# Attention outputs divided by the softmax sums after the value product, with the reciprocals carried through DRAM

## Chip, cores and metric

One Trainium2 chip, 8 cores, one program. Each core holds half of the queries of one of four batch rows in the end (`OWN_TILES`), and computes layer 0 for the whole row. The metric is device microseconds of the slowest core. Engines: PE (TensorE), DVE (VectorE), ACT (ScalarE), POOL (GpSimd), SP (SyncE, which here only issues transfers).

## What is computed

Two layers of x + s * silu(f), s an attention and f a feed-forward, both on the layer-normed x (4 x 512 x 256). Cut to the attention of layer 0:

```python
q = concat([q_nope, rope(q_pe)]); k = concat([k_nope, rope(k_pe)])   # 16 heads
scores = einsum('bhqd,bhkd->bhqk', q, k) * scale                     # causal mask
attn = softmax(scores, axis=-1)
out = einsum('bhqk,bhkd->bhqd', attn, v)
s = out.reshape(b, s, H * HD) @ Wo
```

Layer 1 is the same in latent form, with RMS norms. Its feed-forward takes its weights from a table of 16 values by index (`lut[idx]`).

## The kernel before

The kernel runs six stages one after the other: `start`, `heads` of layer 0, `experts`, `between`, `heads` of layer 1, `finish`. The change lies in `heads`.

`heads` works in 8 pairs p of two heads h = 2p+e. It loops over the heads; each engine has its own program, and semaphores tie them. All in the order of the engine's text:

- PE, head h: scores of the query tiles into PSUM (`scores`: 4 tiles of 128 queries that see 1 to 4 key tiles in layer 0, 2 tiles with 2 and 4 key tiles in layer 1); in odd heads the weight fold of pair p+2 (layer 0); in even heads the projections of the next pair (`queries`, `keys`) and the value product of pair p-2 (`values`, into the one bank `o_ps`, both heads stacked over the partitions, 64 each); the transposes of head h-2 (`turn`).
- ACT: `exps` (exponentials with their row sums in `SM`), copies of the projections, the high parts of the fold, `copy_turned` (the transposed probabilities out of PSUM), in odd heads `out_high(p-2)` ahead of these copies, `lut_high`.
- DVE: `maxes` (row maxima), `normalise(h-1)`: reciprocals of the sums and then one `tensor_scalar` for each query tile, in place on the probabilities `PR`; the low parts of the fold, the rotary products of the next pair (`turns`), selection and preparation of table chunks (`lut_select`, `lut_prepare`), and at an odd head's end `out_low(p-2)`, which releases `o_ps` (`o_copied`).
- POOL: the rest of the rotary embedding of the next pair (`turns`: a product and two sums for each kind), `lut_low` and `lut_leaves`, eight `tensor_scalar` of 128x288 for each chunk.
- SP: stages the weights of pairs 2 to 7 of layer 0 as their buffers come free, then loads the first experts.

Pairs 2 to 6 in layer 0 and 1 to 6 in layer 1 carry one table chunk each: DVE prepares its bits (`lut_prepare`), POOL makes the leaves, DVE selects once in the next even head (`FIRST_LEVEL`, 1152 elements) and twice in the next odd head (`LATER_LEVELS`), ACT takes the high part, POOL the low part, which frees the one leaf buffer.

Products in reduced precision (`matmul3`) need each operand as a high and a low part, so an output leaves `o_ps` as `outs.hi` (ACT) and as `outs.lo` = `o_ps` - `outs.hi` (DVE). `PR` has three heads' room (`BACK`), `t_ps` two banks.

## Time and profile before

| | us |
|---|---|
| median of 3 runs | 466.2 |
| lowest, highest | 463.76, 466.58 |
| span of the profiled execution, slowest core | 462.8 |
| spans of the 8 cores | 455.7 to 462.8 |

| stage of the profiled execution | from, to (us) |
|---|---|
| `heads` of layer 0 | 28 to 194 |
| `experts` and `between` | 195 to 342 |
| `heads` of layer 1 | 342 to 439 |
| `finish` | 440 to 463 |

How to read the rows further down: "busy" leaves out waits and the issuing of transfers; a matmul's end is modelled; a bracket gives the idle time before an instruction and what ended it; "x4" means that four instructions of one line are merged, with the first's shape.

### The profile page before, as it was taken

Reading aid. Unit: us, or ns where it says so; the run is one execution under the profiler, and the core shown is the slowest. Engines: PE = TensorE matmul, PEld = TensorE weight load, DVE = VectorE, ACT = ScalarE, POOL = GpSimd, SP = SyncE. Lnnn points to the kernel's source line nnn. Section 1 sums busy time; section 2 is a strip of 40 time slices with the busy share of each in tenths; the row PEclk is TensorE's granted clock in tenths of the full one; section 3 lists DMA queues with packets and bytes.
Section 4 is the critical chain, followed back from the end, with each engine's and each line's share of the span. In section 5 each row is a group of like instructions: output and inputs, shape, how many; then the busy total and the mean of one; then the engine's idle time right before and its main releaser. Section 6 shows DMA issues by size and latency. Waiting matters only on the chain. (4 is left out here: it accounts for less than half of the span.)

```text
span 462.8 us, 5886 instructions; the slowest of 8 cores (455.7 to 462.8 us)
## 1 busy us (share of the span) xinstructions
PE 348.4 (75%) x1758; PEld 249.6 (54%) x1758; DVE 319.7 (69%) x663; ACT 216.0 (47%) x537; POOL 223.4 (48%) x253
## 2 busy tenths in 40 slices
PE   5764596986977967699977797696768866666596
PEld 3632364653554534387655675475646644444396
DVE  2641897799899997106898989575844888886322
ACT  2541255645655545507363635345534555553341
POOL 1324632666967971035868672130302877774000
PEclk9887888999898969999999899855958999997899
DMA  7140101103300000053354523044000000000000
GB/s 191 64 125 2 40 18 58 40 18 86 121 14 1 13 14 13 2 182 92 111 200 65 199 61 116 1 132 149 5 1 0 1 13 13 15 13 1 0 2 23
DMA packets 14719, 25.68 MB, mean 55 GB/s; under 512 B 2640, under 2 KB 8152, under 8 KB 14560
## 3 DMA queue, kind: packets, MB, share of 16 engines
q1 hardware_dynamic: 12672, 23.24, 16.9%
q10 hardware_dynamic: 2016, 2.07, 1.5%
q8 instruction: 14, 0.23, 0.2%
q14 instruction: 17, 0.14, 0.1%
HBM read 25.02 MB, written 0.28 MB: 55 GB/s over the span
## 5 line engine op out<-in xcount | busy, mean ns | idle before, releaser
L291 POOL TENSOR_SCALAR all_lut_leaf<-all_lut_bit,all_lut_steps,all_lut_table 128x288 f32<-128x288 int32 x128 | 82.1, 656 | 30.3 <-DVE all_lut_bits L282 26.3
L846 ACT ACTIVATE hd_probs<-hd_s_ps,hd_negmax 128x128 f32<-128x128 f32 (+2 forms) x96 | 51.8, 543 | 67.0 <-DVE hd_negmax L900 66.6
L900 DVE TENSOR_REDUCE hd_negmax<-hd_s_ps 128x1 f32<-128x128 f32 (+2 forms) x96 | 45.6, 501 | 27.4 <-PE hd_s_ps L781 15.8
L305 DVE COPY_PREDICATED all_lut_leaf<-all_lut_bits,all_lut_leaf 128x1152 f32<-128x1152 uint8 (+2 forms) x48 | 56.5, 1176 | 3.4 <-POOL all_lut_leaf L291 2.7
L790 PE MATMUL hd_t_ps<-all_identity,hd_probs 128*128 128x128 f32 x256 | 40.9, 283 | 14.8 <-ACT hd_probsT L852 14.4
L908 DVE TENSOR_SCALAR hd_probs<-hd_probs,hd_inv_sums 128x128 f32<-128x128 f32 (+2 forms) x96 | 50.3, 578 | 1.1
L790 PEld LDWEIGHTS hd_t_ps<-all_identity,hd_probs 128*128 128x128 f32 x256 | 28.6, 143 | 32.9 <-DVE hd_probs L908 18.4
L324 POOL TENSOR_TENSOR all_lut_weights_lo<-all_lut_leaf,all_lut_weights_hi 128x288 fp32r<-128x288 f32 x16 | 12.7, 795 | 59.4 <-ACT all_lut_weights_hi L316 59.4
L779 PE MATMUL hd_s_ps<-at0i_KE,hd_QE 128*128 128x128 f32 (+3 forms) x64 | 29.8, 583 | 15.2 <-POOL at0i_KO L958 7.9
L953 POOL TENSOR_TENSOR hd_RS<-hd_RS,at0i_sin 128x512 f32<-128x512 f32 x16 | 21.3, 1332 | 40.4 <-DVE hd_RS L895 39.2
L852 ACT ACTIVATE hd_probsT<-hd_t_ps 128x128 f32<-128x128 f32 (+1 forms) x64 | 25.9, 444 | 22.7 <-PE hd_t_ps L790 22.4
L798 PE MATMUL hd_o_ps<-hd_probsT,at0i_V 128*64 128x512 f32 (+3 forms) x128 | 22.1, 495 | 6.9 <-DVE head_outputs L912 6.2
L316 ACT ACTIVATE all_lut_weights_hi<-all_lut_leaf 128x288 fp32r<-128x288 f32 x16 | 7.1, 444 | 41.3 <-DVE all_lut_leaf L305 40.2
L1179 DVE SCALAR_TENSOR_TENSOR moe_UL<-moe_up_ps,moe_b_up,moe_UH 128x512 fp32r<-128x512 f32 x16 | 11.2, 741 | 21.0 <-ACT moe_UH L1132 21.0
L798 PE MATMUL hd_o_ps<-probsT,at_V 128*64 128x128 f32 (+1 forms) x128 | 14.8, 381 | 14.4 <-DVE head_outputs L912 13.7
L779 PEld LDWEIGHTS hd_s_ps<-at0i_KE,hd_QE 128*128 128x128 f32 x64 | 13.7, 254 | 19.6 <-issue 18.0
L779 PE MATMUL hd_s_ps<-at_KE,hd_QE 128*128 128x256 f32 (+1 forms) x32 | 14.1, 525 | 13.4 <-POOL hd_QO L958 13.3
L1050 POOL TENSOR_TENSOR moe_lo_up<-at_moe_raw_up,moe_hi_up 128x512 fp32r<-128x512 f32 x8 | 10.2, 1279 | 26.1 <-ACT moe_hi_up L1126 26.1
L779 PE MATMUL hd_s_ps<-at0i_KO,hd_QO 128*128 128x128 f32 (+3 forms) x64 | 21.8, 450 | 0.0
L958 POOL TENSOR_TENSOR hd_QE<-all_gate,hd_RS 64x512 f32<-64x512 f32 (+1 forms) x16 | 21.2, 1325 | 1.3
L798 PEld LDWEIGHTS hd_o_ps<-hd_probsT,at0i_V 128*64 128x64 f32 x128 | 10.7, 153 | 19.5 <-issue 15.6
L852 ACT ACTIVATE probsT<-hd_t_ps 128x256 f32<-128x256 f32 (+1 forms) x32 | 15.0, 494 | 11.8 <-PE hd_t_ps L790 11.8
(303 smaller groups left out, 991.3 us busy)
## 6 DMA issues: line engine op xcount, KB each, us to landing
weights_to_fold<-in_fold SPq DMA_DIRECT2D x8, 640.0 KB, 4.8
at0i_stage_fold<-in_fold SPq DMA_DIRECT2D x8, 448.0 KB, 3.8
at_moe_raw_up<-in_w_up SPq DMA_DIRECT2D x8, 256.0 KB, 5.0
at_moe_raw_gate<-in_w_gate SPq DMA_DIRECT2D x8, 256.0 KB, 4.7
at_moe_raw_down<-in_w_down SPq DMA_DIRECT2D x8, 256.0 KB, 3.8
all_lut_index<-in_index ACTq DMA_DIRECT2D x14, 144.0 KB, 2.2
at0i_stage_plain<-in_plain SPq DMA_DIRECT2D x8, 192.0 KB, 3.2
moe_prob_b<-probs SPq DMA_DIRECT2D x1, 1024.0 KB, 7.6
```

The costliest lines, as they stand in the source:

```text
L291: nc.gpsimd.tensor_scalar(g["leaf"][:, i, :], g["bit0"][:], g["steps"][:, i:i + 1], g["table"][:, 2 * i:2 * i + 1], ALU.mult, ALU.add).the ...
L305: nc.vector.copy_predicated(at[:, :, 0, :], mask, at[:, :, gap, :]).then_inc(lut.level_done, 1)
L324: nc.gpsimd.tensor_tensor(g["LL"][:, cols], g["leaf"][:, 0, :], plain(g["LH"][:, cols]), ALU.subtract).then_inc(lut.lo, 1)
L779: nc.tensor.matmul(out, q[:, p % 2, i * P:(i + 1) * P], kk[:, p % st.kbuf, 0:SEES[i] * P], start=True, stop=False)
L790: mm = nc.tensor.transpose(t_ps[i % 2][:, j * P:(j + 1) * P], PR[:, h % BACK, starts[i] + j, :], ident[:])
L798: mm = nc.tensor.matmul(o_ps[e * LAT:(e + 1) * LAT, FIRST[j] * P:NQ], st.V[:, j, :], PT[:, e, j, FIRST[j] * P:NQ], start=j == 0, stop=j == ...
L846: nc.scalar.activation(PR[:, h % BACK, starts[i]:starts[i + 1], :], score(h, i).rearrange("p (j n) -> p j n", j=SEES[i]), ACT.Exp, bias=NM ...
L852: nc.scalar.activation(PT[:, h % 2, 0:SEES[i], i * P:(i + 1) * P], t_ps[i % 2][:, 0:SEES[i] * P].rearrange("p (j n) -> p j n", j=SEES[i]), ...
L900: nc.vector.tensor_reduce(NM[:, h % BACK, i:i + 1], score(h, i), AX.X, ALU.max, negate=True).then_inc(s.max_done, 1)
L908: nc.vector.tensor_scalar(tile, tile, RC[:, h % BACK, i:i + 1], None, ALU.mult).then_inc(s.norm_done, 1)
L953: nc.gpsimd.tensor_tensor(RS[:, r % 2, 0:cols], RS[:, r % 2, 0:cols], sin[:], ALU.mult).then_inc(s.rp_mult, 1)
L958: nc.gpsimd.tensor_tensor(dst, RM[rows, r % 2, 0:cols], RS[rows, r % 2, 0:cols], ALU.add).then_inc(s.rp_done, 1)
```

## The change

The probabilities of heads 0 to 13 are no longer scaled. DVE still takes the reciprocals (`invert`); SP writes those of a pair to DRAM (128 partitions x 2 heads x tiles, as single 4-byte values in query order) and reads them back twice, each head's row spread over 64 partitions of the place where `outs.hi` of that pair will go (`spread_to`). DVE multiplies `o_ps` by them as it leaves PSUM (`out_scaled`, in the place of `out_low`) into the place of `outs.lo`, which releases `o_ps`. ACT makes the high part from there (`out_high(p-3)`, now in even heads), POOL the low part (`out_low(p-3)`). The last pair is scaled as before and leaves `o_ps` as before.

```diff
+        "UNSPLIT0": at("head_outputs0_unsplit", outs, F32, 0), "UNSPLIT1": at("head_outputs1_unsplit", 2 * PAIRS * OWN, F32, 0),
...
-        NM, SM, RC = (k.sb(n, [P, BACK, TILES]) for n in ("negmax", "sums", "inv_sums"))
+        NM, SM = (k.sb(n, [P, BACK, TILES]) for n in ("negmax", "sums"))
+        RC = k.sb("inv_sums", [P, 2, 2, TILES])
+        unsplit = halves(g[f"UNSPLIT{layer}"], NQ)
+        spread_to, scaled = (lambda p: unsplit.hi[:, p, :]), (lambda p: unsplit.lo[:, p, :])
+        inv_dram = nc.dram_tensor(f"inv_sums{layer}", [PAIRS, 2, NQ], F32, kind="Internal").ap()
```

On SP (the staging of one pair is now a function `stage`, and the expert loads stand inside the loop at p = 4):

```diff
+            def spread_inverses(p):
+                sp.wait_ge(s.inv_done, 2 * (p + 1))
+                sp.dma_start(inv_dram[p].rearrange("e (i q) -> q e i", i=TILES), RC[:, p % 2],
+                             allow_slow_non_contiguous=True).then_inc(s.inv_stored, 16)
+                sp.wait_ge(s.inv_stored, 16 * (p + 1))
+                for e in range(2):
+                    sp.dma_start(spread_to(p)[e * LAT:(e + 1) * LAT, :],
+                                 inv_dram[p, e:e + 1].to_broadcast([LAT, NQ])).then_inc(spread[p % 2], 16)
...
             if layer == 0:
-                for p in range(FOLDED, PAIRS):
...
+                stage(2)
+                stage(3)
+            for p in range(PAIRS - 1):
+                if layer == 0 and p + 4 < PAIRS:
+                    stage(p + 4)
+                if layer == 0 and p == 4:
...
+                spread_inverses(p)
```

On PE:

```diff
             def turn(h, i):
-                pe.wait_ge(s.norm_done, TILES * h + i + 1)
+                if h < HEADS - 2:
+                    pe.wait_ge(s.exp_done, TILES * h + i + 1)
+                else:
+                    pe.wait_ge(s.norm_done, TILES * (h - (HEADS - 2)) + i + 1)
```

On ACT:

```diff
             def out_high(p):
-                act.wait_ge(s.o_ready, p + 1)
-                nc.scalar.activation(st.outs.hi[:, p, :], o_ps[:], ACT.Copy).then_inc(s.o_hi, 1)
+                if p < PAIRS - 1:
+                    act.wait_ge(s.o_copied, p + 1)
+                    nc.scalar.activation(st.outs.hi[:, p, :], scaled(p), ACT.Copy).then_inc(s.o_hi, 1)
+                else:
...
-                if e == 1 and p >= 2:
-                    out_high(p - 2)
+                if e == 0 and p >= 3:
+                    out_high(p - 3)
...
-            out_high(PAIRS - 2)
+            out_high(PAIRS - 3)
             for h in (HEADS - 2, HEADS - 1):
                 for i in range(TILES):
                     copy_turned(h, i)
+            out_high(PAIRS - 2)
             out_high(PAIRS - 1)
```

On DVE:

```diff
+            def invert(h):
+                p, e = divmod(h, 2)
+                dve.wait_ge(s.exp_done, TILES * (h + 1))
+                wait(dve, s.inv_stored, 16 * (p - 1))
+                nc.vector.reciprocal(RC[:, p % 2, e, :], SM[:, h % BACK, :]).then_inc(s.inv_done, 1)
...
+            def out_scaled(p):
+                dve.wait_ge(s.o_ready, p + 1)
+                dve.wait_ge(spread[p % 2], 32 * (p // 2 + 1))
+                nc.vector.tensor_tensor(scaled(p), o_ps[:], spread_to(p), ALU.mult).then_inc(s.o_copied, 1)
...
-                    normalise(h - 1)
+                    (normalise if h - 1 >= HEADS - 2 else invert)(h - 1)
...
-                    out_low(p - 2)
+                    out_scaled(p - 2)
...
-            for p in (PAIRS - 2, PAIRS - 1):
-                out_low(p)
+            out_scaled(PAIRS - 2)
+            out_low(PAIRS - 1)
```

On POOL:

```diff
+            def out_low(p):
+                pool.wait_ge(s.o_hi, p + 1)
+                nc.gpsimd.tensor_tensor(st.outs.lo[:, p, :], scaled(p), plain(st.outs.hi[:, p, :]), ALU.subtract)
...
                 pool.wait_ge(s.rp_done, 2 * NK * min(p + 2, PAIRS))
+                if p >= 3:
+                    out_low(p - 3)
...
+            out_low(PAIRS - 3)
+            out_low(PAIRS - 2)
```

## Rows read from the trace of the kernel before

**Rows 1.** The page, busy time, share of the span and instructions of each engine.

```profile
PE 348.4 (75%) x1758; PEld 249.6 (54%) x1758; DVE 319.7 (69%) x663; ACT 216.0 (47%) x537; POOL 223.4 (48%) x253
```

**Rows 2.** Busy time by stretches, one pair of layer 0 and one of layer 1.

```profile
133.99:152.55 18.56, 15.52 (x78) 9.83 (x78) 18.16 (x39) 10.31 (x32) 14.44 (x16) 0.91 0.03 9
...
385.30:396.60 11.30, 7.68 (x52) 5.52 (x52) 9.79 (x24) 5.68 (x16) 8.79 (x13) 1.00 0.05 15
```

**Rows 3.** Timeline of DVE, layer 0: start, length, line, operation [idle before <-releaser].

```profile
88.67 2.56 DVE L908 TENSOR_SCALAR hd_probs<-hd_probs,hd_inv_sums 128x128 f32<-128x128 f32 x4
...
98.30 1.27 DVE L908 TENSOR_SCALAR hd_probs<-hd_probs,hd_inv_sums 128x128 f32<-128x128 f32 x4
...
135.18 1.79 DVE L908 TENSOR_SCALAR hd_probs<-hd_probs,hd_inv_sums 128x128 f32<-128x128 f32 x4
...
140.33 1.92 DVE L305 COPY_PREDICATED all_lut_leaf<-all_lut_bits,all_lut_leaf 128x1152 f32<-128x1152 uint8 x1
...
143.33 4.39 DVE L908 TENSOR_SCALAR hd_probs<-hd_probs,hd_inv_sums 128x128 f32<-128x128 f32 x4
...
148.17 0.54 DVE L387 TENSOR_TENSOR at0i_plain_lo<-at0i_stage_plain,at0i_plain_hi 128x384 fp32r<-128x384 f32 x1
148.64 1.31 DVE L305 COPY_PREDICATED all_lut_leaf<-all_lut_bits,all_lut_leaf 128x576 f32<-128x576 uint8 x2
```

**Rows 4.** Groups of DVE's instructions by shape, 143 to 148 us: busy us, mean ns.

```profile
L908 DVE TENSOR_SCALAR hd_probs<-hd_probs,hd_inv_sums 128x384 f32<-128x384 f32 x1 | 1.5, 1490 | 0.0
```

**Rows 5.** Timeline of POOL, layer 0.

```profile
132.02 0.79 POOL L324 TENSOR_TENSOR all_lut_weights_lo<-all_lut_leaf,all_lut_weights_hi 128x288 fp32r<-128x288 f32 x1 [3.47 <-ACT all_lut_weights_hi L316]
...
141.01 2.33 POOL L958 TENSOR_TENSOR hd_QO<-all_gate,hd_RS 64x512 f32<-64x512 f32 x1
...
146.17 1.26 POOL L958 TENSOR_TENSOR at0i_KO<-all_gate,hd_RS 64x512 f32<-64x512 f32 x1
150.57 0.81 POOL L324 TENSOR_TENSOR all_lut_weights_lo<-all_lut_leaf,all_lut_weights_hi 128x288 fp32r<-128x288 f32 x1 [3.13 <-ACT all_lut_weights_hi L316]
...
169.10 4.95 POOL L291 TENSOR_SCALAR all_lut_leaf<-all_lut_bit,all_lut_steps,all_lut_table 128x288 f32<-128x288 int32 x8 [0.20 <-DVE all_lut_bits L282]
```

**Rows 6.** Timeline of PE, layer 0.

```profile
134.21 2.37 PE L798 MATMUL hd_o_ps<-hd_probsT,at0i_V 128*64 128x512 f32 x16 [1.85 <-DVE head_outputs L912]
...
170.29 4.47 PE L798 MATMUL hd_o_ps<-hd_probsT,at0i_V 128*64 128x512 f32 x16 [0.79 <-DVE head_outputs L912]
```

**Rows 7.** Timeline of DVE, layer 1.

```profile
378.82 1.96 DVE L305 COPY_PREDICATED all_lut_leaf<-all_lut_bits,all_lut_leaf 128x1152 f32<-128x1152 uint8 x1 [0.31 <-POOL all_lut_leaf L291]
...
381.19 1.22 DVE L908 TENSOR_SCALAR hd_probs<-hd_probs,hd_inv_sums 128x256 f32<-128x256 f32 x2
382.33 1.33 DVE L305 COPY_PREDICATED all_lut_leaf<-all_lut_bits,all_lut_leaf 128x576 f32<-128x576 uint8 x2
```

**Rows 8.** Timeline of POOL, layer 1.

```profile
373.99 4.79 POOL L291 TENSOR_SCALAR all_lut_leaf<-all_lut_bit,all_lut_steps,all_lut_table 128x288 f32<-128x288 int32 x8 [0.20 <-DVE all_lut_bits L282]
...
379.56 1.78 POOL L958 TENSOR_TENSOR hd_QE<-all_gate,hd_RS 64x256 f32<-64x256 f32 x1
381.41 0.72 POOL L958 TENSOR_TENSOR hd_QO<-all_gate,hd_RS 64x256 f32<-64x256 f32 x1
...
385.27 4.79 POOL L291 TENSOR_SCALAR all_lut_leaf<-all_lut_bit,all_lut_steps,all_lut_table 128x288 f32<-128x288 int32 x8 [0.20 <-DVE all_lut_bits L282]
```

**Rows 9.** Timeline of DVE and ACT at the end of layer 0's heads.

```profile
171.06 0.16 DVE L904 RECIPROCAL hd_inv_sums<-hd_sums 128x4 f32<-128x4 f32 x1
...
176.80 1.45 DVE L305 COPY_PREDICATED all_lut_leaf<-all_lut_bits,all_lut_leaf 128x1152 f32<-128x1152 uint8 x1
...
185.58 0.60 ACT L857 ACTIVATE head_outputs<-hd_o_ps 128x512 fp32r<-128x512 f32 x1 [1.93 <-PE hd_o_ps L798]
```

**Rows 10.** Transfers by line: KB each, median us to landing.

```profile
at0i_stage_plain<-in_plain SPq DMA_DIRECT2D x8, 192.0 KB, 3.2
```

**Rows 11.** Waits of SP's queue: us in total, times, longest.

```profile
SPq L1020 <- DMA probs<-moe_probT: 1.6, 1, 1.6
```

More of the change, by code:

```diff
@@ L703, in heads @@
         s = k.named("qn_ready qn_copied rp_ready rp_read rp_mult rp_done s_ready max_done exp_done inv_done norm_done "
-                    "t_ready t_copied o_ready o_hi o_copied")
+                    "t_ready t_copied o_ready o_copied o_hi inv_stored")
+        spread = [k.sem(f"inv_spread{i}") for i in range(2)]
         if layer == 0:
@@ L722, in _, with stage @@
         def _(sp):
-            if layer == 0:
-                for p in range(FOLDED, PAIRS):
-                    wait(sp, folds.sem.wvo_ready, p - 3)
-                    stage_fold(sp, a, g, staged, p)
-                    wait(sp, folds.sem.plain_lo_done, p - 3)
-                    stage_plain(sp, a, g, staged, p)
-                for e in range(2):
-                    for n in KINDS:
-                        load_expert(sp, a, moe, n, e)
+            def stage(p):
+                wait(sp, folds.sem.wvo_ready, p - 3)
+                stage_fold(sp, a, g, staged, p)
+                wait(sp, folds.sem.plain_lo_done, p - 3)
+                stage_plain(sp, a, g, staged, p)
+            def spread_inverses(p):
[6 more added lines that the diff above has]
+                                 inv_dram[p, e:e + 1].to_broadcast([LAT, NQ])).then_inc(spread[p % 2], 16)
+            if layer == 0:
+                stage(2)
[4 more added lines that the diff above has]
+                if layer == 0 and p == 4:
+                    for e in range(2):
+                        for n in KINDS:
+                            load_expert(sp, a, moe, n, e)
+                spread_inverses(p)
         @block.tensor
@@ L855, in out_high @@
             def out_high(p):
-                act.wait_ge(s.o_ready, p + 1)
-                nc.scalar.activation(st.outs.hi[:, p, :], o_ps[:], ACT.Copy).then_inc(s.o_hi, 1)
+                if p < PAIRS - 1:
+                    act.wait_ge(s.o_copied, p + 1)
+                    nc.scalar.activation(st.outs.hi[:, p, :], scaled(p), ACT.Copy).then_inc(s.o_hi, 1)
+                else:
+                    act.wait_ge(s.o_ready, p + 1)
+                    nc.scalar.activation(st.outs.hi[:, p, :], o_ps[:], ACT.Copy).then_inc(s.o_hi, 1)
             queries(0)
```

8 lines of the change are left out of this document (4 added, 4 removed).

## The prediction, made before the changed kernel was run

> **What bounds the kernel now.** I read the page first. VectorE (DVE) is busy 69% of the span and TensorE (PE) 75%, and no engine is full over the whole of it [rows 1], so a share of busy time settles nothing. The busy time by stretches shows that the two attention stages differ. In layer 0 a pair of heads that carries a table chunk takes 18.56 us, and DVE is busy 18.16 of them [rows 2]: there DVE is the bound. In layer 1 a pair takes 11.28 us and DVE is busy 9.8 [rows 2]: there it is not full. So I followed the timelines of DVE, GpSimd (POOL) and PE through one pair of each.
>
> Layer 0: DVE does the scalings of head 9 (1.79 us) and of head 10 (4.39), end to end with its other work [rows 3]. The scaling is dear because of its company: one 128x384 scaling takes 1490 ns while POOL works on the rotary products [rows 4], where all four of head 5 took 1.27 us while POOL rested [rows 3]. POOL starts a cycle with the chunk's low part at 132.02 and ends its last rotary product at 146.17+1.26 = 147.43, 15.4 us later, then rests until 150.57 [rows 5]. PE waits 1.85 us for DVE to free `o_ps` [rows 6].
>
> Layer 1: a loop through the table runs POOL leaves 373.99 to 378.78, DVE first selection 378.82 to 380.78, one maximum, reciprocal, scaling (1.22), later selections to 383.66, ACT high part, POOL low part, next leaves at 385.27 [rows 7, 8]. 385.27-373.99 = 11.28 is exactly the pair's time: this loop is the bound, and the scaling is one link of it.
>
> **The change, part by part.** A pair is two heads; what is said of one holds for each that carries a chunk.
>
> (a) Scaling removed for heads 0 to 13. In the layer-0 pair it is 6.17 us of 18.16 on DVE [rows 2, 3], leaving 12.0. The unscaled transposes wait for `exp_done`, earlier than before. The reciprocals stay.
>
> (b) `out_scaled` on DVE takes the place of `out_low` on DVE. Both read one 128x512 PSUM tile and one SBUF tile; `out_low` took 0.67 us [rows 3]. Cost 0. It frees `o_ps` alone, without ACT's copy first. ACT's `out_high` (0.60 [rows 9]) moves from the odd head, where it stood between the exponentials and the copies for which PE waits, to the even head, where PE is busy with projections; that is 0.5 off the path.
>
> (c) `out_low` goes to POOL, reading two SBUF tiles of 128x512. No such row exists. The nearest are POOL's rotary sum, which reads two SBUF tiles of 64x512 in 1.26 us, and the low part of a chunk, 128x288 in 0.79 [rows 5]; 512 columns by the latter's rate are 1.40. I take 1.27 and the usual 0.08 between two, 1.35 per pair (bounds 1.26 and 1.40, 0.2 us in all). In layer 1 it is half as wide: 0.80, from the 0.72 of a 64x256 sum [rows 8].
>
> (d) The transfers. SP writes 1024 separate 4-byte values per pair (512 in layer 1), waits, and issues two broadcasts of 64 partitions. Nothing like the scattered write is in the trace. Bounds: below, the 16 KB store of probabilities, for which SP waited 1.6 us [rows 11]; above, I allow three times that, 5. The broadcasts move 256 KB; staging 192 KB took 3.2 [rows 10]. So 5 to 8 us in all, and I take 5.5. The reciprocals of pair p are ready early in pair p+1 and `out_scaled(p)` runs at the end of pair p+2, nearly two pairs later, over 30 us in layer 0 and about 19 in layer 1. Cost 0, hidden by these pairs' scores. Behind the waiting SP stand the staging of pair p+5, which must itself wait for a fold in the odd head that follows, and the expert loads, which start some 8 us later than at present but are wanted only after the stage. At the stage's end the cover is shorter, see the rivals.
>
> **What bounds layer 0 next.** DVE has 12.0 us of work; PE is busy 15.5 of the 18.56 [rows 2]. POOL has 15.4+1.35 = 16.8. Of the 15.4, 1.06 is the rotary sum that took 2.33 instead of 1.27 while DVE ran the first selection [rows 3, 5]; that stays. But POOL's rest, 147.43 to 150.57, is where the later selections (1.31 [rows 3]) and the low part of the plain weights (0.54 [rows 3]) now run unhurt. With POOL busy nearly all the time they fall on its sums. Bounds for that: below, 0 (they hit a gap); above, all of selections, low part and chunk preparation, 3.1. The first selection cost POOL 1.06 of its 1.9; I take 0.8. POOL's cycle is 17.6, against 18.56: 0.96 gained per pair. Three such pairs lie between the scores of head 8 and those of head 14: **2.9 us** (bounds: with a cycle of 15.7, neither meeting, 8.4; the other bound is the slower rival).
>
> Before that, in the pair of heads 6 and 7, DVE comes late to head 6's maxima behind head 4's scaling of 2.56 us [rows 3] and the router; 1.6 us of it returns (ACT's fold then ends last), and 0.8 more by (b) and head 5's scaling. **2.4 us** (bounds 1.0 and 3.5). Heads 0 to 3 wait for the router's chains and for ACT: 0.
>
> In head 14 PE again waited for `o_ps` and then ran the value products in 4.47 us, at the lower clock, against 2.37 [rows 6]; so the last maximum was late and the first selection began at 176.80 [rows 9], though POOL's leaves had ended at 169.10+4.95 = 174.05 [rows 5]. With `o_ps` free in time the selection follows the leaves: at most 2.75 us; I take 2.3, for the clock may stay low. At the stage's end ACT's copies no longer wait behind `out_high` of pair 6 at 185.58 [rows 9]: 0.5. **2.8 us** (0.5 to 5, the far end with the products at 2.37).
>
> **Layer 1.** Start: the scaling of head 2, of the same two tiles as the one of 1.22 [rows 7], stands on DVE right before the preparation that releases the first leaves: **1.1**. Loop: without the scaling the link from reciprocal to later selections shortens by 1.14 (its 1.22 less the overlap of neighbouring instructions), to 10.14. POOL's own cycle: from the leaves' start to the last sum's end 382.13-373.99 = 8.14 [rows 8], plus 0.80, plus 0.99 for the low part and the step to the leaves (as 132.02 to 133.01 in layer 0) = 9.9, just under it. The later selections now end up beside POOL's last sum and its `out_low`; estimate 0.45 for the meeting. 10.6 against 11.28, 0.7 in each of five pairs: **3.5** (0 to 5.7). End: copies without `out_high` before them 0.4, and a shorter PE pause before pair 5's value products 0.5: **0.9** (0.4 to 2).
>
> **Sum.** 2.4+2.9+2.8+1.1+3.5+0.9 = 13.6. The profiled execution spans 462.8 us, so 449.2 by its own time. The median of the three runs shown is 466.2, 3.4 above that span, and the gain is the same: 466.2-13.6 = **452.6 us**, 2.9% faster.
>
> **The rivals.** The measurement can tell about 1% (4.7 us) from no change.
>
> Forecast, gains of 8 to 20 us: 0.55, its own range 446 to 458.
>
> Port meetings eat most. DVE and POOL slow each other wherever both work on SBUF; POOL's cycle in layer 0 stays near 18.3 and the loop in layer 1 near 11. For: rows 4. Left are 2.4, 1, 1.1, 1 and little else, about 5: **461 us**, 0.17.
>
> More than forecast. DVE's selections hit POOL's gaps and the clock stays high with a busier PE: POOL's cycle 15.7 to 16.8, layer 1 at 10.14, tail 5: about 23 us, **443**, 0.15. Against: POOL has few gaps left.
>
> Slower: POOL becomes a longer bound than DVE was. If the whole 3.1 us of DVE's two-operand and conversion work is lost to POOL, its layer-0 cycle is 16.8+3.1 = 19.9, 1.35 above now, over four pairs 5.4; in layer 1 8.14+0.80+0.99+2.6 = 12.5, 1.25 above, over five pairs 6.2; the tail gains nothing. 11.6-2.4-1.1-0.9 = +7: **473 us**. It decides from a POOL cycle above 18.56. For: the 2.33 and 1.78 sums [rows 5, 8]. Against: in the stretch of the dear scalings POOL's sums kept their 1.26 [rows 5], and only DVE lost. 0.07. The Trainium skill (SBUF — State Buffer, "Who interferes with whom") says that a DVE instruction with two SBUF inputs or in a two-port mode and a POOL instruction exclude each other for the whole instruction, which gives this case. The rotary sum beside the selection agrees with it; POOL's undisturbed sums beside the scalings show that the loss can be almost all on one side.
>
> Late reciprocals. At the end of layer 0 the reciprocals of head 13 are ready at 171.2 [rows 9] and `out_scaled` of pair 6 can run from 185.5 (where ACT's `out_high` began [rows 9]): 14 us, 11 with a shorter tail; in layer 1 much the same. If write and broadcasts take longer, each microsecond costs one, twice. Transfers of 17 us would give 452.6+2x6 = **465 us**. 0.04. The Trainium skill (DMA: Bandwidth & Descriptors, "Specifications") says that pieces under 512 B make the DMA engine read, modify and write; no row here shows its price for 4-byte pieces.
>
> That nothing happens, because the removed scaling was hidden, is excluded in layer 0 by DVE's 98% and is inside the second case for layer 1 (the last 0.02).
>
> **How the numbers follow.** Faster by over 1% (under 461.5): forecast 0.55, more 0.15, half of the second case 0.08: 0.78. Slower: 0.08. Same: 0.14. The range leaves out the slower case, part of the late one and the far ends of "more": 444 to 461.
>
> **What would show it.** Right: DVE busy near 12 us of a layer-0 pair of 17.6; POOL without a rest over 1 us there; values no longer waiting for DVE; layer-1 leaves 10.6 apart; SP's wait for the store under 5 us and no wait of `out_scaled` for a transfer. Wrong: a pair near 18.5 with POOL full, leaves 11.3 apart, or DVE idle until the broadcast lands.

## The result, and the profile after

The changed kernel takes **557.3 us** (median of 4, 556.4 to 559.4) beside 465.6 for the kernel before: ratio 1.200, 95% interval 1.196 to 1.204. The prediction was 452.6. Its profiled execution spans 554.6 us, 91.8 more than before. Medians here and below are of all executions of a kernel; ratios and intervals leave out those in which one half of the chip ran slow at a lower clock.

The page's busy times, for [rows 1]:

```profile
PE 365.6 (66%) x1758; PEld 261.5 (47%) x1758; DVE 284.0 (51%) x579; ACT 217.1 (39%) x537; POOL 233.8 (42%) x267
```

DVE lost 36 us of work: the scalings of 14 heads are gone. So the time is not work but waiting. The waits of the engines (us in total, times, longest):

```profile
PE hd_o_ps L826 <- DVE head_outputs_unsplit L954: 99.1, 12, 17.9
...
DVE head_outputs_unsplit L954 <- DMA head_outputs_unsplit<-inv_sums: 76.0, 10, 13.3
```

and those of SP's queue:

```profile
SPq L744 <- DMA inv_sums<-hd_inv_sums: 215.7, 12, 23.5
```

Read from the second fence up: SP waits 215.7 us in 12 waits for its own small stores (L740 writes the reciprocals, L744 is the broadcast behind the wait); DVE's scaled copy (L954) waits for the broadcasts; PE's value products wait for DVE to free `o_ps`. [rows 11] had a wait of 1.6 for the nearest store of before.

The timeline of SP in `heads` of layer 1 (start, length, line, operation):

```profile
442.18 0.57 SPq L740 DMA_DIRECT2D inv_sums<-hd_inv_sums  x1
460.13 1.07 SPq L744 DMA_DIRECT2D head_outputs_unsplit<-inv_sums  x2
461.25 0.57 SPq L740 DMA_DIRECT2D inv_sums<-hd_inv_sums  x1
478.74 1.07 SPq L744 DMA_DIRECT2D head_outputs_unsplit<-inv_sums  x2
479.86 0.57 SPq L740 DMA_DIRECT2D inv_sums<-hd_inv_sums  x1
499.99 3.31 SPq L744 DMA_DIRECT2D head_outputs_unsplit<-inv_sums  x2
503.35 0.57 SPq L740 DMA_DIRECT2D inv_sums<-hd_inv_sums  x1
522.13 1.07 SPq L744 DMA_DIRECT2D head_outputs_unsplit<-inv_sums  x2
```

and DVE's scaled copies there (the bracket: idle before, and what ended it):

```profile
471.93 0.42 DVE L954 TENSOR_TENSOR head_outputs_unsplit<-hd_o_ps,head_outputs_unsplit 128x256 f32<-128x256 f32 x1 [8.24 <-DMA head_outputs_unsplit<-inv_sums]
...
491.55 0.42 DVE L954 TENSOR_TENSOR head_outputs_unsplit<-hd_o_ps,head_outputs_unsplit 128x256 f32<-128x256 f32 x1 [9.17 <-DMA head_outputs_unsplit<-inv_sums]
...
525.27 0.42 DVE L954 TENSOR_TENSOR head_outputs_unsplit<-hd_o_ps,head_outputs_unsplit 128x256 f32<-128x256 f32 x1 [7.31 <-DMA head_outputs_unsplit<-inv_sums]
```

A store of 2 KB keeps SP for 17.5 to 20.1 us (461.25 to 478.74, 479.86 to 499.99). SP writes, waits and broadcasts one pair after the other, so no pair can be shorter than this: broadcasts are 18.6 to 22.1 us apart, where a pair took 11.28 [rows 2]. And a broadcast with the next store behind it (460.13) is only there at 471.93, 11.8 us later, while the last one, with nothing behind it (522.13), is there at 525.27, 3.1 us later.

The moving is not what takes long. The busy share of the 16 DMA engines and what they moved, in 40 slices of 188 to 208 us (layer 0, 0.5 us each; a store is issued at 188.01 and SP's wait for it ends at 207.49):

```profile
DMA  0049339675300000000000000000000000000000
GB/s 0 0 16 49 86 53 174 123 151 67 106 2 0 0 0 0 0 0 0 0 0 0 0 0 0 0 0 0 0 0 0 0 0 0 0 0 0 0 0 0
```

After 194 us nothing moves, and the completion comes 13.5 us later. The Trainium skill (DMA: Bandwidth & Descriptors, "Anatomy of one DMA — SWDGE (gpsimd) path") says of a DMA issued by GpSimd that its semaphore is written only once the last byte is confirmed in the target memory, and quotes that this can be surprisingly long in HBM. The store here is issued by SP; its 13.5 us between the last movement and the semaphore are in line with that.

Where the 91.8 us lie, by the first rotary shuffle of DVE and the last `out_low` of each stage. After (the same lines of before are at 31.75, 193.56, 345.42 and 438.64 in its timeline):

```profile
29.39 0.73 DVE L928 STREAM_SHUFFLE hd_RS<-hd_fold_ps 128x512 f32<-128x512 f32 x1
...
218.69 0.69 DVE L958 TENSOR_TENSOR head_outputs<-hd_o_ps,head_outputs 128x512 fp32r<-128x512 f32 x1 [5.35 <-ACT head_outputs L889]
...
372.24 0.44 DVE L928 STREAM_SHUFFLE hd_RS<-hd_pj_ps 128x256 f32<-128x256 f32 x1
...
528.54 0.42 DVE L958 TENSOR_TENSOR head_outputs<-hd_o_ps,head_outputs 128x256 fp32r<-128x256 f32 x1 [2.85 <-ACT head_outputs L889]
```

Layer 0's heads took 161.8 us and take 189.3 (+27.5); layer 1's took 93.2 and take 156.3 (+63.1); the rest adds 1.2. Layer 1 suffers more because its pair is the shorter one against the same 18 to 22 us. The starved PE (busy 65 of the 141 us from 384 to 525) also loses clock there: 0.72 of full speed in the mean of that stretch, against 1.00 in [rows 2].

### The profile page after: what moved, and what is told of

Read it like the earlier page. It is cut to its first block and busy times, and to the rows that moved or that the text cites. A ratio compares the mean times of both kernels' runs of the same rounds, so it can differ in the third digit from the quotient of the medians.

```text
span 554.6 us, 5896 instructions; the slowest of 8 cores (543.4 to 554.6 us)
## 1 busy us (share of the span) xinstructions
PE 365.6 (66%) x1758; PEld 261.5 (47%) x1758; DVE 284.0 (51%) x579; ACT 217.1 (39%) x537; POOL 233.8 (42%) x267
## 5 line engine op out<-in xcount | busy, mean ns | idle before, releaser
L307 DVE COPY_PREDICATED all_lut_leaf<-all_lut_bits,all_lut_leaf 128x1152 f32<-128x1152 uint8 (+2 forms) x48 | 60.7, 1264 | 3.1 <-POOL all_lut_leaf L293 1.5
L826 PE MATMUL hd_o_ps<-probsT,at_V 128*64 128x128 f32 (+1 forms) x128 | 19.4, 470 | 63.1 <-DVE head_outputs_unsplit L954 63.1
L818 PE MATMUL hd_t_ps<-all_identity,hd_probs 128*128 128x128 f32 x256 | 44.0, 300 | 19.0 <-ACT hd_probsT L880 12.4
L826 PE MATMUL hd_o_ps<-hd_probsT,at0i_V 128*64 128x512 f32 (+3 forms) x128 | 26.2, 567 | 36.0 <-DVE head_outputs_unsplit L954 36.0
L818 PEld LDWEIGHTS hd_t_ps<-all_identity,hd_probs 128*128 128x128 f32 x256 | 30.7, 152 | 38.6 <-issue 31.9
L954 DVE TENSOR_TENSOR head_outputs_unsplit<-hd_o_ps,head_outputs_unsplit 128x512 f32<-128x512 f32 (+1 forms) x14 | 7.8, 554 | 76.0 <-DMA head_outputs_unsplit<-inv_sums 76.0
L826 PEld LDWEIGHTS hd_o_ps<-probsT,at_V 128*64 128x64 f32 x128 | 12.7, 195 | 68.7 <-issue 67.1
L999 POOL TENSOR_TENSOR hd_RS<-hd_RS,at0i_sin 128x512 f32<-128x512 f32 x16 | 23.4, 1462 | 41.6 <-DVE hd_RS L928 38.5
L1008 POOL TENSOR_TENSOR head_outputs<-head_outputs_unsplit,head_outputs 128x512 fp32r<-128x512 f32 (+1 forms) x14 | 14.9, 1067 | 61.3 <-ACT head_outputs L886 60.7
L804 PE MATMUL hd_s_ps<-at_KE,hd_QE 128*128 128x256 f32 (+1 forms) x32 | 16.1, 591 | 12.3 <-ACT hd_probs L874 7.8
L927 DVE TENSOR_TENSOR all_gate<-hd_fold_ps,at0i_cos 128x512 f32<-128x512 f32 x16 | 10.9, 683 | 22.8 <-PE hd_fold_ps L78 22.8
L1233 DVE SCALAR_TENSOR_TENSOR moe_UL<-moe_up_ps,moe_b_up,moe_UH 128x512 fp32r<-128x512 f32 x16 | 11.2, 742 | 22.1 <-ACT moe_UH L1186 22.1
```

The costliest lines, as they stand in the source:

```text
L307: nc.vector.copy_predicated(at[:, :, 0, :], mask, at[:, :, gap, :]).then_inc(lut.level_done, 1)
L804: nc.tensor.matmul(out, q[:, p % 2, i * P:(i + 1) * P], kk[:, p % st.kbuf, 0:SEES[i] * P], start=True, stop=False)
L818: mm = nc.tensor.transpose(t_ps[i % 2][:, j * P:(j + 1) * P], PR[:, h % BACK, starts[i] + j, :], ident[:])
L826: mm = nc.tensor.matmul(o_ps[e * LAT:(e + 1) * LAT, FIRST[j] * P:NQ], st.V[:, j, :], PT[:, e, j, FIRST[j] * P:NQ], start=j == 0, stop=j == ...
L999: nc.gpsimd.tensor_tensor(RS[:, r % 2, 0:cols], RS[:, r % 2, 0:cols], sin[:], ALU.mult).then_inc(s.rp_mult, 1)
L1008: nc.gpsimd.tensor_tensor(st.outs.lo[:, p, :], scaled(p), plain(st.outs.hi[:, p, :]), ALU.subtract)
```

## The experiments

Theory A: a store of single 4-byte values to DRAM completes late by itself, and that makes the broadcasts late. Theory B: the broadcasts, or the store only in their company, are the slow part. Theory C: the transfers matter little; the rearranged work costs.

### No transfers at all

```diff
-                sp.dma_start(inv_dram[p].rearrange("e (i q) -> q e i", i=TILES), RC[:, p % 2],
-                             allow_slow_non_contiguous=True).then_inc(s.inv_stored, 16)
-                sp.wait_ge(s.inv_stored, 16 * (p + 1))
-                for e in range(2):
-                    sp.dma_start(spread_to(p)[e * LAT:(e + 1) * LAT, :],
-                                 inv_dram[p, e:e + 1].to_broadcast([LAT, NQ])).then_inc(spread[p % 2], 16)
...
-                wait(dve, s.inv_stored, 16 * (p - 1))
...
-                dve.wait_ge(spread[p % 2], 32 * (p // 2 + 1))
-                nc.vector.tensor_tensor(scaled(p), o_ps[:], spread_to(p), ALU.mult).then_inc(s.o_copied, 1)
+                nc.vector.tensor_tensor(scaled(p), o_ps[:], st.cos[:, 0:NQ], ALU.mult).then_inc(s.o_copied, 1)
```

> This kernel keeps everything of the change on DVE, POOL, ScalarE and TensorE, and leaves the transfers out: no reciprocal is stored or broadcast, and the product is multiplied by a table of cosines that is in place from the start (so the head outputs have wrong sizes, and the time is what is read). Theory A (the transfers are late, the rest went as the prediction has it): about 452 us, 446 to 458, ratio to the kernel before 0.96 to 0.98, and no idle time ahead of the scaled copies put down to a DMA. Theory C (the rearranged work, with POOL's longer cycle and the meetings at the port, is what costs): over 500 us, most of the 92 us stay.

Measured: 457.1 us beside 464.9, ratio 0.988 (0.980 to 0.996). Theory C falls: with the transfers gone, the loss is gone. But it is 457, not 452; the 4.5 us missing are taken up with the prediction's own steps below.

### The stores alone

```diff
-                for e in range(2):
-                    sp.dma_start(spread_to(p)[e * LAT:(e + 1) * LAT, :],
-                                 inv_dram[p, e:e + 1].to_broadcast([LAT, NQ])).then_inc(spread[p % 2], 16)
...
-                dve.wait_ge(spread[p % 2], 32 * (p // 2 + 1))
-                nc.vector.tensor_tensor(scaled(p), o_ps[:], spread_to(p), ALU.mult).then_inc(s.o_copied, 1)
+                nc.vector.tensor_tensor(scaled(p), o_ps[:], st.cos[:, 0:NQ], ALU.mult).then_inc(s.o_copied, 1)
```

> The stores of the reciprocals stay (1024 pieces of 4 bytes a pair in layer 0, 512 in layer 1) and SP waits for each as before; the broadcasts are left out, and the product is multiplied by the table of cosines, so nothing but the reuse of the reciprocal buffer waits for a store. Theory A (a store of 4-byte pieces completes late by itself): SP's waits for inv_stored stay at 10 us or more in every pair, 12 or more in the median; the kernel is at 452 to 490, since only layer 1, whose pairs are shorter than a store, can be held by the buffer. Theory B (a store is slow only because the broadcast of 2 KB rows is ahead of it in the queue, or the broadcasts are the slow part): SP's waits fall to 5 us or less and the kernel is at 452.

Measured: 476.9 us, ratio 1.035 (1.017 to 1.053). SP's timeline in layer 0 (the line after each store is what SP did as soon as the wait was over):

```profile
60.00 0.38 SPq L739 DMA_DIRECT2D inv_sums<-hd_inv_sums  x1
72.77 0.33 SPq L394 DMA_DIRECT2D at0i_stage_fold<-in_fold  x1
...
78.50 0.38 SPq L739 DMA_DIRECT2D inv_sums<-hd_inv_sums  x1
96.50 0.33 SPq L394 DMA_DIRECT2D at0i_stage_fold<-in_fold  x1
...
97.35 0.43 SPq L739 DMA_DIRECT2D inv_sums<-hd_inv_sums  x1
113.44 0.33 SPq L394 DMA_DIRECT2D at0i_stage_fold<-in_fold  x1
...
114.29 0.43 SPq L739 DMA_DIRECT2D inv_sums<-hd_inv_sums  x1
132.10 0.33 SPq L670 DMA_DIRECT2D at_moe_raw_up<-in_w_up  x1
```

12.8, 18.0, 16.1 and 17.8 us with no broadcast anywhere: in layer 0 the store is slow by itself, which is theory A. In layer 1 its 512 pieces take less:

```profile
361.10 63.59 SPq L739 DMA_DIRECT2D inv_sums<-hd_inv_sums  x7
```

Seven stores are issued within 63.6 us, each only after the one before it has landed, so one takes at most 10.5 us in the mean (12.5 on the core where they are furthest apart; core 7 has a median of 9.7 us from issue to landing). The pairs of layer 1 stay at 10.3 to 11.2 us on the profiled core. In the changed kernel the same store kept SP for 17.5 to 20.1 us in the timeline above. (The first store of layer 1 there, which has no broadcast just ahead of it, took 8.0 to 8.4 us on four cores and 13.7 to 18.5 on the others.) So in layer 1, where most of the loss lies, the store alone makes up about half of its time there, and the rest appears only in the company of the broadcasts: that part of theory B stands.

The reason I gave for the kernel's time is only part of it. DVE waits for the reciprocals' buffer on four of the eight cores (0.8 to 6.7 us in all), but not on the profiled one. There it waits for the table indices, which ACT loads on its own queue:

```profile
DVE all_lut_bits L277 <- DMA all_lut_index<-in_index: 7.1, 2, 6.7
```

The `heads` of layer 0 take 164.1 us on the profiled core against 156.4 without transfers, and the one wait of 6.7 us lies in them. Layer 1 is 2.5 us longer (at a granted clock of 0.76 there against 0.90), the other stages 5.0; these were not traced.

### The broadcasts alone

```diff
-                sp.dma_start(inv_dram[p].rearrange("e (i q) -> q e i", i=TILES), RC[:, p % 2],
-                             allow_slow_non_contiguous=True).then_inc(s.inv_stored, 16)
-                sp.wait_ge(s.inv_stored, 16 * (p + 1))
+                if p == 0:
+                    sp.wait_ge(s.inv_done, 2)
+                    sp.dma_start(inv_dram.rearrange("p e q -> (p e) q"), st.cos[0:2 * PAIRS, 0:NQ]).then_inc(s.inv_stored, 16)
+                    sp.wait_ge(s.inv_stored, 16)
...
-                wait(dve, s.inv_stored, 16 * (p - 1))
```

> The broadcasts of every pair stay, at the same place in SP's order (after both reciprocals of the pair); the stores of 4-byte pieces are left out, and one store of whole rows of cosines in each layer gives the broadcasts something to read, so the sizes of the outputs are wrong. Theory A: a broadcast lands 3 to 6 us after issue, as the last one of each layer did (5.2 and 3.1 us), long ahead of its scaled copy; 450 to 458 us, ratio 0.965 to 0.985. Theory B (the broadcasts, 256 KB written a pair, are the slow part or are slow beside the staging): landings of 10 us and more stay, and the kernel is over 500.

Measured: 457.7 us, ratio 0.989 (0.981 to 0.998). From issue to landing a broadcast takes 2.9 and 2.6 us (median of a layer). Alone they cost nothing, so B falls as far as the broadcasts by themselves are meant. That store and broadcast lengthen each other is not excluded by either run alone; the layer-1 stores above (about 10 us alone, 17.5 to 20.1 together) say that they do.

### Fewer pieces, then the same pieces elsewhere

First the count: each partition's reciprocals as one piece, 128 pieces a store, values in another order.

```diff
-        inv_dram = nc.dram_tensor(f"inv_sums{layer}", [PAIRS, 2, NQ], F32, kind="Internal").ap()
+        inv_dram = nc.dram_tensor(f"inv_sums{layer}", [PAIRS, P, 2 * TILES], F32, kind="Internal").ap()
...
-                sp.dma_start(inv_dram[p].rearrange("e (i q) -> q e i", i=TILES), RC[:, p % 2],
-                             allow_slow_non_contiguous=True).then_inc(s.inv_stored, 16)
+                sp.dma_start(inv_dram[p], RC[:, p % 2].rearrange("p e i -> p (e i)")).then_inc(s.inv_stored, 16)
...
-                                 inv_dram[p, e:e + 1].to_broadcast([LAT, NQ])).then_inc(spread[p % 2], 16)
+                                 inv_dram[p].rearrange("(e q) x -> e (q x)", e=2)[e:e + 1].to_broadcast([LAT, NQ])).then_inc(spread[p % 2], 16)
```

> Store and broadcast both stay with the same bytes and the same waits; the store writes each partition's 8 (layer 1: 4) reciprocals as one piece of 32 (16) bytes, 128 pieces instead of 1024 (512). The values come back in another order, so the outputs are wrong; nothing else differs. Theory A with the count of pieces as its cause: the store's wait falls from 13 to 20 us to 5 or less, and the time to 450 to 460. Rival: what costs is any store to DRAM of pieces far below 512 bytes followed by a read, whatever their count: the wait stays over 10 us and the time over 520. Between the two, a wait of 7 to 9 us would leave the loop of SP under the 18 us of a pair in layer 0 but at the edge of the 11 us of layer 1: 455 to 475.

Measured: 457.7 us, ratio 0.990 (0.979 to 1.000), with store and broadcasts in place. The store lands in 1.4 us. But three things had changed at once: the count of pieces, their size, and how many of them fall near each other in DRAM. The stores alone (broadcasts left out as above), in three other layouts, tell these apart.

Eight-byte pieces, 512 of them:

```diff
-                sp.dma_start(inv_dram[p].rearrange("e (i q) -> q e i", i=TILES), RC[:, p % 2],
+                sp.dma_start(inv_dram[p].rearrange("e (a q b) -> q e a b", b=2, q=P), RC[:, p % 2].rearrange("q e (a b) -> q e a b", b=2),
```

> As the kernel with stores alone (no broadcasts; the product multiplied by a table of cosines, so the head outputs are wrong), with the reciprocals in another order in DRAM: two of one partition side by side, so 512 pieces of 8 bytes a pair in layer 0 where there were 1024 of 4. That kernel's SP was free again 12.8, 18.0, 16.1 and 17.8 us after the stores of layer 0. If the count of pieces sets the time of a store: 6.5 to 9 us. If it is that a piece is under some size, whatever the count: 13 to 18 as before. If it is that pieces of neighbouring partitions fall into the same stretch of DRAM: also less, about half, since each stretch holds half as many.

Four-byte pieces, 1024, each in 64 bytes of its own:

```diff
-        inv_dram = nc.dram_tensor(f"inv_sums{layer}", [PAIRS, 2, NQ], F32, kind="Internal").ap()
+        inv_dram = nc.dram_tensor(f"inv_sums{layer}", [PAIRS, 2, NQ, 16], F32, kind="Internal").ap()
...
-                sp.dma_start(inv_dram[p].rearrange("e (i q) -> q e i", i=TILES), RC[:, p % 2],
+                sp.dma_start(inv_dram[p, :, :, 0].rearrange("e (i q) -> q e i", i=TILES), RC[:, p % 2],
```

> As the kernel with stores alone, 1024 pieces of 4 bytes, but each goes to a 64-byte stretch of DRAM of its own (the rest of it stays unwritten). Count of pieces sets the time: 13 to 18 us a store as before, kernel 470 to 480 us. Pieces that share a stretch wait for one another: 5 us or less, kernel about 457 us.

Four-byte pieces, 1024, the 8 of a partition in 64 bytes of its own:

```diff
-        inv_dram = nc.dram_tensor(f"inv_sums{layer}", [PAIRS, 2, NQ], F32, kind="Internal").ap()
+        inv_dram = nc.dram_tensor(f"inv_sums{layer}", [PAIRS, P, 8, 2], F32, kind="Internal").ap()
...
-                sp.dma_start(inv_dram[p].rearrange("e (i q) -> q e i", i=TILES), RC[:, p % 2],
+                sp.dma_start(inv_dram[p, :, 0:2 * TILES, 0].rearrange("q (e i) -> q e i", i=TILES), RC[:, p % 2],
```

> As the kernel with stores alone, 1024 pieces of 4 bytes, but the 8 pieces of one partition (4 in layer 1) lie together in 64 bytes of their own, every second 4 bytes of them unwritten, so that no two partitions write into the same 64 bytes. Count of pieces sets the time: 13 to 18 us. Sharing between pieces of one partition is what costs: 13 to 18 us as well, where the kernel with a stretch per piece is fast. Sharing between different partitions is what costs: 5 us or less, about 457 us.

The rows of transfers by line (count, KB, median us from issue to landing; 4.0 KB is layer 0, 2.0 KB layer 1). Eight-byte pieces:

```profile
inv_sums<-hd_inv_sums SPq DMA_DIRECT2D x7, 4.0 KB, 7.0
inv_sums<-hd_inv_sums SPq DMA_DIRECT2D x7, 2.0 KB, 4.2
```

64 bytes for each piece:

```profile
inv_sums<-hd_inv_sums SPq DMA_DIRECT2D x7, 4.0 KB, 2.7
inv_sums<-hd_inv_sums SPq DMA_DIRECT2D x7, 2.0 KB, 1.9
```

64 bytes for each partition:

```profile
inv_sums<-hd_inv_sums SPq DMA_DIRECT2D x7, 4.0 KB, 8.6
inv_sums<-hd_inv_sums SPq DMA_DIRECT2D x7, 2.0 KB, 3.2
```

The second is the clean one. The same 1024 pieces of 4 bytes, from the same places in SBUF, in the same queue (both profiles count 25694 packets); only the addresses in DRAM are further apart, and 13 to 18 us become 2.7. So the 13 to 18 us come neither from the count nor from the size of the pieces, but from 16 of them lying close together, in each 64 bytes. The third shows that it does not need two partitions: 8 pieces of one partition in 64 bytes take 8.6, 4 of them (layer 1) 3.2. My expectation there allowed 13 to 18 or 5 and less; it is between, by how many share. Layer 1 has the same order at half the pieces: 1.9 us with one of 512 pieces in 64 bytes, 3.2 with 4, about 10 with 16.

These medians are of one core. Over the cores the 1024 pieces take 2.5 to 4.1 us with one in 64 bytes and 5.9 to 9.8 with eight, so that step is well clear of the spread. The count seems to matter in second place: with 8 to each 64 bytes, 1024 pieces take 8.6, 512 take 7.0 (4.0 to 7.4 over the cores) and 256 (eight-byte pieces, layer 1) 4.2 (3.4 to 6.2); these ranges overlap. Kernel times: 458.6 (0.988, 0.982 to 0.994), 460.1 (its two executions 456.8 and 463.4) and 456.8 us (0.984, 0.979 to 0.989), all near the kernel without transfers.

The Trainium skill (DMA: Bandwidth & Descriptors, "Specifications") has pieces under 512 bytes read, modified and written. All the 4-byte layouts fall under that rule, and in layer 0 they take from 2.7 to 18.0 us: the size of the piece alone does not set the cost here.

Is it 64 bytes, or a longer stretch? The third layout once more, with the partitions 512 bytes apart:

```diff
-        inv_dram = nc.dram_tensor(f"inv_sums{layer}", [PAIRS, P, 8, 2], F32, kind="Internal").ap()
+        inv_dram = nc.dram_tensor(f"inv_sums{layer}", [PAIRS, P, 128], F32, kind="Internal").ap()
...
-                sp.dma_start(inv_dram[p, :, 0:2 * TILES, 0].rearrange("q (e i) -> q e i", i=TILES), RC[:, p % 2],
+                sp.dma_start(inv_dram[p, :, 0:4 * TILES].rearrange("q (e i two) -> q e i two", i=TILES, two=2)[:, :, :, 0], RC[:, p % 2],
```

> As the kernel with stores alone whose partitions write 8 pieces of 4 bytes into 64 bytes of their own (8.6 us from issue to landing in layer 0, 3.2 in layer 1), but the 64 bytes of the partitions are 512 bytes apart in DRAM instead of 64. If what costs is the sharing of 64 bytes: again 8 to 9 us and 3 to 4. If the stretch that counts is 512 bytes (there 64 pieces shared one; here 8 do, as in the kernel with a stretch per piece, which landed in 2.7 and 1.9): 2 to 4 us in both layers. The kernel's time is 455 to 460 either way.

```profile
inv_sums<-hd_inv_sums SPq DMA_DIRECT2D x7, 4.0 KB, 7.9
inv_sums<-hd_inv_sums SPq DMA_DIRECT2D x7, 2.0 KB, 2.8
```

Almost as before (456.6 us, 0.983, 0.979 to 0.987). This layout and the fast one spread their 1024 pieces over the same 64 KB, and both put 8 pieces into each 512 bytes; yet one takes 7.9 us and the other 2.7. So neither the extent in DRAM nor a stretch of 512 bytes is the cause: how close the pieces lie within 64 bytes is. Lengths between were not tried (in the fast layout a 256-byte stretch held 4 pieces), nor any below 64.

### The change with its reciprocals in another order

If neighbours are to be kept apart, the 4 reciprocals of a partition and head can be one piece of 16 bytes, with 4 such in 64 bytes. The broadcast then brings each row in that order, and DVE puts it right by the way it reads:

```diff
-                sp.dma_start(inv_dram[p].rearrange("e (i q) -> q e i", i=TILES), RC[:, p % 2],
+                sp.dma_start(inv_dram[p].rearrange("e (q i) -> q e i", i=TILES), RC[:, p % 2],
...
-                nc.vector.tensor_tensor(scaled(p), o_ps[:], spread_to(p), ALU.mult).then_inc(s.o_copied, 1)
+                nc.vector.tensor_tensor(scaled(p).rearrange("p (i q) -> p i q", i=TILES), o_ps[:].rearrange("p (i q) -> p i q", i=TILES),
+                                        spread_to(p).rearrange("p (q i) -> p i q", i=TILES), ALU.mult).then_inc(s.o_copied, 1)
```

> The whole change with right values: the store keeps the 4 reciprocals of a partition and head together (256 pieces of 16 bytes in layer 0, 256 of 8 bytes in layer 1, for 1024 and 512 of 4), the broadcast copies the rows in that order, and the scaled copy on VectorE reads the row in steps of 4 (2) elements. Theory A by the count of pieces: the store's wait is 2 to 5 us in layer 0 (1.4 us for 128 pieces), under the pair's 18 and 11 us, nothing waits for it, and the time is that of the kernel without transfers, 455 to 459 us, ratio 0.98 to 0.995. If reading in steps makes the scaled copy twice as long, it is 0.65 us more a pair in layer 0 and 0.41 in layer 1: 459 to 464. If pieces under a size are what costs, whatever the count: over 500.

> The kernel that reads the reciprocals in place, unchanged, timed again for a narrower interval beside the kernel before: ratio 0.98 to 0.99, 456 to 459 us.

Measured: 457.9 us (ratio 0.986, 0.977 to 0.994), and again 458.8 us beside 464.4 (0.988, 0.984 to 0.991). One change of order turns 20% slower into 1.2% faster: this version beats both kernels. The groups of DVE's scaled copies (busy us, mean ns | idle before):

```profile
L954 DVE TENSOR_TENSOR head_outputs_unsplit<-hd_o_ps,head_outputs_unsplit 128x512 f32<-128x512 f32 x7 | 7.4, 1062 | 1.4 <-PE hd_o_ps L826 1.4
L954 DVE TENSOR_TENSOR head_outputs_unsplit<-hd_o_ps,head_outputs_unsplit 128x256 f32<-128x256 f32 x7 | 2.9, 411 | 0.5 <-PE hd_o_ps L826 0.5
```

They wait for no DMA any more. Reading in steps of 4 elements costs 1062 ns where the changed kernel took 685; in steps of 2 (layer 1) 411, nothing more than its 424. The margin in layer 1 is thin: its store still has 8 pieces in each 64 bytes, landed in 6.0 us in one profile and 3.0 in the other, and kept SP for up to 10.0 us, where the one-piece layout needed 1.4.

### The low part back on DVE

On the kernel above, `out_low` of pairs 0 to 6 moves from POOL to DVE, at the end of the even heads.

```diff
-                nc.gpsimd.tensor_tensor(st.outs.lo[:, p, :], scaled(p), plain(st.outs.hi[:, p, :]), ALU.subtract)
...
+                src = scaled(p) if p < PAIRS - 1 else o_ps[:]
+                nc.vector.tensor_tensor(st.outs.lo[:, p, :], src, plain(st.outs.hi[:, p, :]), ALU.subtract)
```

> The kernel that reads the reciprocals in place, with the low part of the outputs taken by VectorE at the end of the even heads instead of by GpSimd (right values). In that kernel POOL rests 2.2 us a pair of layer 0 ahead of the chunk's low part, for ScalarE's high part. If POOL's own cycle is the bound (the prediction's 17.6 with 1.35 of the low part in it): about 0.7 to 1.3 us less a pair, 3 to 6 in all, 452 to 455. If the bound is the chain from the leaves through VectorE's selections and ScalarE's high part, POOL just rests 1.3 longer: 456 to 460, no change.

Measured: 459.3 us, ratio 0.989 (0.986 to 0.991): no difference to 0.988. POOL's timeline in layer 0:

```profile
127.53 0.79 POOL L326 TENSOR_TENSOR all_lut_weights_lo<-all_lut_leaf,all_lut_weights_hi 128x288 fp32r<-128x288 f32 x1 [2.98 <-ACT all_lut_weights_hi L318]
...
145.55 0.79 POOL L326 TENSOR_TENSOR all_lut_weights_lo<-all_lut_leaf,all_lut_weights_hi 128x288 fp32r<-128x288 f32 x1 [2.97 <-ACT all_lut_weights_hi L318]
```

POOL has 1.35 us less to do per pair, and the pair takes 18.0 us all the same; POOL rests 3.0 for the chunk's high part. POOL's own work was not the bound. That DVE has the work instead may hide a small gain.

### A broadcast right behind a slow store

The slow layout of the changed kernel, but SP issues the broadcasts at once, from rows of cosines; it waits for a store only before the next one.

```diff
+                if p == 0:
+                    sp.dma_start(cos_dram.rearrange("p e q -> (p e) q"), st.cos[0:2 * PAIRS, 0:NQ]).then_inc(s.cos_stored, 16)
+                    sp.wait_ge(s.cos_stored, 16)
+                wait(sp, s.inv_stored, 16 * p)
                 sp.dma_start(inv_dram[p].rearrange("e (i q) -> q e i", i=TILES), RC[:, p % 2],
...
-                sp.wait_ge(s.inv_stored, 16 * (p + 1))
...
-                                 inv_dram[p, e:e + 1].to_broadcast([LAT, NQ])).then_inc(spread[p % 2], 16)
+                                 cos_dram[p, e:e + 1].to_broadcast([LAT, NQ])).then_inc(spread[p % 2], 16)
```

> The stores of the changed kernel (1024 and 512 values of 4 bytes, 16 of them in each 64 bytes), with the broadcasts issued right behind each without waiting for it; they read rows of cosines stored at the start, so the outputs have wrong sizes. SP waits for a store only before it issues the next one. If a broadcast is late only because SP waits for the store before it issues it: the broadcasts land 3 to 5 us after issue, well before their scaled copies, and the time is that of the kernel with stores alone, 470 to 480 us. If a slow store also holds back what is moved on the same queue (in the changed kernel broadcasts followed by a store landed 12 to 14 us after issue, the last one of a stage 5.2 and 3.1): the broadcasts land with the store or later, 12 us and more; the scaled copies of layer 1, whose pairs are shorter, wait for a DMA, and the time is 480 to 530 us.

Measured: 507.6 us (500.6 to 508.1) beside 464.4. The cores of the profiled execution span from 460.0 to 506.3 us, so this time is rough. Transfers by line:

```profile
all_lut_index<-in_index ACTq DMA_DIRECT2D x14, 144.0 KB, 8.8
...
head_outputs_unsplit<-cos_rows SPq DMA_DIRECT2D x14, 128.0 KB, 18.4
...
head_outputs_unsplit<-cos_rows SPq DMA_DIRECT2D x14, 64.0 KB, 18.1
```

The same broadcasts land 18.4 and 18.1 us after issue, which alone took 2.9 and 2.6. So a broadcast is late in two ways in the changed kernel: it is issued late, and then it is held back by the next store. The table indices, which ACT issues on its own queue, are held as well: 8.8 us against 2.1 in the kernel without transfers and 7.7 with the stores alone. The cost is not confined to the queue of the store, and here DVE waits longer for the indices than for the broadcasts:

```profile
DVE all_lut_bits L277 <- DMA all_lut_index<-in_index: 34.0, 4, 13.5
...
DVE head_outputs_unsplit L958 <- DMA head_outputs_unsplit<-cos_rows: 18.5, 3, 8.5
```

So the time of this run is not the price of late broadcasts alone. In the changed kernel DVE has no such wait for the indices in `heads`.

## Why the prediction was wrong

**The step that failed** is (d): the scattered write "Bounds: below, ... 1.6 us; above, I allow three times that, 5", hence "5 to 8 us in all, and I take 5.5 ... Cost 0, hidden". The store alone took 12.8 to 18.0 us in layer 0, about ten times the row it was taken from [rows 11], and about 10 in layer 1; in the changed kernel a store of layer 1 took 17.5 to 20.1, and with its broadcast about 30 (442.18 to 471.93). The term that was put at 0 measured about 100 us (557.3 against 457.1 without transfers). The row of [rows 11] is a store of whole rows; nothing in it bore on 16 single values in each 64 bytes, and a factor of three on a row of another kind is no bound.

The second half of the step was the form of the sum. I compared a latency (5.5) with a cover (over 30 and about 19 us) once. But SP's store, wait and broadcast are a loop, once per pair, and a loop is compared with the pair. In layer 1 the broadcasts come 20.7 us apart in the mean of the six steps (the last three run from 460.13 to 522.13), against 11.28: 9.4 lost in each, some 56 of the 63.1 us, and no cover helps. The prediction had sized the broadcasts by the 3.2 us of the staging [rows 10], and alone they do take 2.9 and 2.6; what it left out is that store and broadcast delay each other. The rival "late reciprocals" had the right mechanism at the wrong place: it charged each microsecond "twice", at the stage ends, and gave 465 for 17 us of transfers. The waits of the copies begin in mid-stage (the copies of pairs 3 on in layer 0).

**What is left with the transfers harmless** can be held against the sum of 13.6. Kernel without transfers, DVE:

```profile
31.73 0.73 DVE L921 STREAM_SHUFFLE hd_RS<-hd_fold_ps 128x512 f32<-128x512 f32 x1
...
188.18 0.69 DVE L949 TENSOR_TENSOR head_outputs<-hd_o_ps,head_outputs 128x512 fp32r<-128x512 f32 x1 [6.96 <-ACT head_outputs L882]
...
339.82 0.44 DVE L921 STREAM_SHUFFLE hd_RS<-hd_pj_ps 128x256 f32<-128x256 f32 x1
...
429.63 0.42 DVE L949 TENSOR_TENSOR head_outputs<-hd_o_ps,head_outputs 128x256 fp32r<-128x256 f32 x1 [5.09 <-ACT head_outputs L882]
```

The stretches run from the first to the last of these lines of each stage, cut at the shuffles in between (99.99 and 152.67 in layer 0, 102.12 and 157.66 before; 358.54 in layer 1, 365.79 before):

| term | predicted | measured |
|---|---|---|
| layer 0, up to the three pairs | 2.4 | 70.4 - 68.3 = 2.1 |
| layer 0, three pairs | 2.9 | 55.5 - 52.7 = 2.9 |
| layer 0, end | 2.8 | 35.9 - 35.5 = 0.4 |
| layer 1, start | 1.1 | 20.4 - 18.7 = 1.7 |
| layer 1, loop and end | 4.4 | 72.9 - 71.1 = 1.8 |

8.9 by these stretches, 7.8 by the medians (464.9 to 457.1): the second case ("port meetings", 461) and the forecast were about equally near.

- (a) The scaling left, but DVE's work fell less than "leaving 12.0": 42.6 us in the three pairs, 14.2 each. Other instructions grew in its place. In the kernel without transfers:

```profile
141.38 1.29 DVE L389 TENSOR_TENSOR at0i_plain_lo<-at0i_stage_plain,at0i_plain_hi 128x384 fp32r<-128x384 f32 x1
142.59 2.38 DVE L307 COPY_PREDICATED all_lut_leaf<-all_lut_bits,all_lut_leaf 128x576 f32<-128x576 uint8 x2
```

[rows 3] has 0.54 and 1.31 for them, in POOL's rest; here POOL's sums and its `out_low` run from 139.66 to 143.79 with pauses under 0.1 us. The prediction had named this meeting, but had put its price, 0.8 us, on POOL; these 1.8 us fell on DVE.
- (b), (c) The scaled copy takes 0.67 to 0.69, as said; POOL's `out_low` 1.26 to 1.47, a little above the 1.27 taken, and 0.72 to 0.83 in layer 1 (0.80 taken).
- The pair of 17.6 came out as 17.56, but not for the reason given. "POOL without a rest over 1 us" is refuted: POOL rests about 1.75 us a pair in the kernel without transfers and up to 2.2 in the read-in-place kernel, and relieving it changes nothing. So the match of 17.56 is luck: a sum of POOL's work that POOL does not fill. Which ring of waits sets 17.6 was not tried.

```profile
144.01 0.84 POOL L326 TENSOR_TENSOR all_lut_weights_lo<-all_lut_leaf,all_lut_weights_hi 128x288 fp32r<-128x288 f32 x1 [2.21 <-ACT all_lut_weights_hi L318]
```

- End of layer 0: "with `o_ps` free in time the selection follows the leaves" failed. PE still waited 0.77 us for `o_ps` and the value products of that pair took 4.53, as before (4.47 [rows 6]).

```profile
164.93 4.53 PE L819 MATMUL hd_o_ps<-hd_probsT,at0i_V 128*64 128x512 f32 x16 [0.77 <-DVE head_outputs_unsplit L945]
```

- Layer 1: the loop is 10.5 us a pair in the mean of four (358.54 to 400.69), as predicted (10.6); before it was 11.1 (365.79 to 410.35). But the end after it is 0.6 us longer (28.9 against 28.3) instead of shorter; why was not tried.
